# Attention with V as the stationary operand: rounded part and remainder, outputs divided and stored transposed

## Chip, cores and metric

The kernel runs on one NeuronCore of one Trainium2 chip. The metric is the device time of one execution in microseconds. The engines are TensorE (PE, with its weight loads as PEld), VectorE (DVE), ScalarE (ACT), GpSimd (POOL) and SyncE (SP, which only issues DMAs).

## What is computed

One decoder layer over x of shape (2, 1024, 256): causal self-attention with 16 heads of 64, cross-attention to a context of 154 rows with 16 heads of 16, and a feed-forward part with one shared and eight routed experts (the best two per token). Each part sits behind a layer norm and is added to x. The change is in the first part:

```
q = einsum('bse,hed->bhsd', x, Wq) + bq;  k, v likewise        # h = 16, d = 64, e = 256
scores = einsum('bhsd,bhtd->bhst', q, k) / sqrt(64), causal mask
attn = softmax(scores);  out = einsum('bhst,bhtd->bhsd', attn, v)
x = x + out.reshape(B, S, 1024) @ Wo + bo
```

## The kernel before

**Stages.** The prelude (to 56 us) loads and normalizes x, turns it (xT_hi, xT_lo) and makes the parts of the first q, k and v. The attention loop follows: 16 turns, one per pair of heads p (8) and batch b (2). Then comes the tile loop over 16 tiles of 128 tokens (output projection with Wo, cross-attention, routing logits), then the FFN.

**A turn** (functions `turn` of each engine) has 16 steps s = 0..15: row block i = s // 2 (128 queries) of head h = s % 2, so P of step s has i + 1 blocks of 128 x 128, causal. Per step:

- TensorE: wait for the exponential of s; transpose P's blocks into PSUM banks tp0/tp1 (line 1238); scores of step s + 2 (1223, 1226); perhaps a slot of the next turn's projections (1208); then P times V (1255), with a block of P transposed as the stationary operand and 64 columns of V moving, both fp32.
- VectorE: copy tp0 to probT (713), row maximum of s + 2 (702), perhaps the rounded parts of the next turn's q and k (687, 692) or the copy of V (696), reciprocal of the row sum (722), and the output times it, into o_turn (726).
- ScalarE: copy tp1 to probT (1038), exponential of s + 2 (1029), perhaps take a projection from PSUM and add the bias (1023).
- GpSimd: the remainders of q and k (549, 556), of the weights once per pair (535), and the store of each finished 128 x 128 block of outputs to DRAM (572).

`chunks` says which bank a piece uses: steps with up to 4 blocks have one piece, in bank s % 2; longer ones have 4 blocks in bank 0 and the rest in bank 1. The order on each engine is written out by hand; engines meet only at semaphores. `SLOTS` holds six projections and two turnings of V, `SLOT_OF` their steps. `fresh` has two buffers, so ScalarE may take projection k only when GpSimd is through with k - 2:

```python
if k >= 2:
    act.wait_ge(lo_ready, t * QK + k - 1)
```

VectorE begins a turn with one small copy of biases at line 708, if a next turn exists.

**Behind the loop**, SyncE loads outputs by tile (420) and masks (424); TensorE transposes the outputs of a tile in two times four blocks (1332, 1339), ScalarE and VectorE copy them to oT (1090, 828), and 1350 multiplies by Wo. The remainder subtraction from PSUM that the FFN makes for its input blocks is line 922, its second matmul line 1412.

## Time and profile before

| | |
|---|---|
| Median of three runs | 1547.03 us (1540.63 to 1549.54) |
| Span of the profiled execution | 1545.1 us |
| Mean granted TensorE clock | 0.974 |
| Busy: PE, DVE, ACT, POOL | 1397.5, 1130.7, 709.9, 593.4 us |
| Attention loop | about 56 to 792 us |
| Tile loop | about 793 to 1105 us |
| FFN | about 1105 to 1545 us |

The profiled execution is one on its own; its time beyond the span is not recorded, and the median lies 1.9 us above its span. Busy times of PE overlap within its pipeline, so distances between starts tell its pace better. A wait is named by the instruction that ended it.

### The profile page before, as it was taken

The numbers are of one execution on the slowest core, as the hardware profiler recorded it, in microseconds if no ns is written. First come the engines' busy times: TensorE is split into PE (matmuls) and PEld (weight loads), VectorE is DVE, ScalarE is ACT, GpSimd is POOL, SyncE is SP. The second block draws the span as 40 slices with busy tenths as digits, with TensorE's granted clock in tenths as the row PEclk, the third lists the DMA queues.
The fourth block names the chain that finished last, engine by engine and source line by source line (L and its number), as shares of the span: only waits on it lengthen the run. The fifth ranks groups of instructions, "written<-read, shape, count | busy, mean of one in ns | idle before, by whom it ended". The sixth has DMA issues, their size and how long they took to land.

```text
span 1545.1 us, 31556 instructions
## 1 busy us (share of the span) xinstructions
PE 1397.5 (90%) x10254; PEld 1261.4 (82%) x10254; DVE 1130.7 (73%) x2435; ACT 709.9 (46%) x1557; POOL 593.4 (38%) x573
## 2 busy tenths in 40 slices
PE   4799999999999999999988999999678999999996
PEld 2688888888888888888877888888577888888896
DVE  5766666666766666766657888877556888888887
ACT  2344444544444444544434444444324555665541
POOL 4643544334445343544100101100263445555466
PEclk9899999999999999999999999998689999999998
DMA  7200000000000000000111111100334566666534
GB/s 226 66 24 11 19 15 10 20 14 20 12 10 22 10 22 12 10 12 11 44 41 35 39 39 39 54 28 7 128 128 144 191 193 203 192 201 204 193 118 140
DMA packets 88215, 112.32 MB, mean 73 GB/s; under 512 B 21458, under 2 KB 74982, under 8 KB 88038
## 3 DMA queue, kind: packets, MB, share of 16 engines
q1 hardware_dynamic: 80230, 92.81, 18.9%
q0 software_dynamic: 7936, 18.89, 3.9%
q8 instruction: 28, 0.46, 0.1%
q14 instruction: 21, 0.17, 0.0%
HBM read 82.83 MB, written 28.84 MB: 72 GB/s over the span
## 4 chain that ended last, share of the span: by engine, by line
PE 56%; DVE 22%; issue 9%; DMA 5%; ACT 4%; POOL 2%; SPq 1%; DVEq 1%; ACTq 0%; POOLq 0%
PE acc L1255 15%; PE sc L1223 6%; PE tp L1238 6%; PE acc L1208 6%; PE acc L1412 5%; DMA arena<-x_sorted 4%; DVE arena_r L915 4%; PE acc L1350 3%; DVE arena_r L692 3%; PE sc L1398 2%; DVE arena L713 2%; PE acc L1379 2%; POOL x_sorted L616 2%; DVE arena_r L875 2%; PE sc L1285 2%
## 5 line engine op out<-in xcount | busy, mean ns | idle before, releaser
L1029 ACT ACTIVATE arena<-sc,arena 128x128 f32<-128x128 f32 (+7 forms) x256 | 189.7, 741 | 324.0 <-DVE arena L702 323.9
L1255 PEld LDWEIGHTS acc<-arena 128*128 128x128 f32 x2304 | 283.0, 192 | 56.8 <-DVE arena L713 26.2
L1255 PE MATMUL acc<-arena 128*128 128x64 f32 x2304 | 297.2, 274 | 32.5 <-DVE arena L713 16.2
L702 DVE TENSOR_REDUCE arena<-sc 128x1 f32<-128x128 f32 (+7 forms) x256 | 193.3, 756 | 59.5 <-PE sc L1226 59.2
L607 POOL TENSOR_TENSOR arena_r<-arena,arena_r 128x512 fp32r<-128x512 f32 x100 | 164.9, 1667 | 179.0 <-ACT arena_r L1115 179.0
L1223 PE MATMUL sc<-arena_r 128*128 128x512 f32 (+3 forms) x768 | 200.4, 369 | 0.0
L1412 PE MATMUL acc<-arena_r 128*128 128x256 f32 x1488 | 189.9, 287 | 10.2 <-DVE arena_r L916 10.1
L1412 PEld LDWEIGHTS acc<-arena_r 128*128 128x128 f32 x1488 | 183.6, 194 | 11.7 <-issue 9.2
L726 DVE TENSOR_SCALAR arena<-acc,arena 128x64 f32<-128x64 f32 x256 | 72.7, 284 | 163.5 <-PE acc L1255 159.5
L1123 ACT ACTIVATE arena<-sc,b1T 128x256 f32<-128x256 f32 x248 | 104.1, 471 | 190.8 <-PE sc L1398 148.4
L556 POOL TENSOR_TENSOR arena_r<-arena,arena_r 64x512 fp32r<-64x512 f32 x128 | 163.4, 1276 | 62.7 <-DVE arena_r L692 57.1
L572 POOL DMA_DIRECT2D attention_out<-arena x128 | 70.3, 549 | 291.1 <-DVE arena L726 283.4
L1238 PE MATMUL tp<-ident,arena 128*128 128x128 f32 x1152 | 169.4, 274 | 1.3 <-ACT arena L1029 1.3
L915 DVE CAST arena_r<-arena 128x512 fp32r<-128x512 f32 x124 | 125.6, 1013 | 39.0 <-ACT arena L1123 38.2
L1238 PEld LDWEIGHTS tp<-ident,arena 128*128 128x128 f32 x1152 | 136.9, 153 | 1.5 <-issue 1.4
L1398 PE MATMUL sc<-arena_r 128*128 128x256 f32 x1104 | 136.5, 283 | 0.0
L1223 PEld LDWEIGHTS sc<-arena_r 128*128 128x128 f32 x768 | 125.9, 191 | 10.7
L1398 PEld LDWEIGHTS sc<-arena_r 128*128 128x128 f32 x1104 | 134.0, 192 | 0.5 <-DVE arena_r L875 0.3
L713 DVE COPY arena<-tp 128x512 f32<-128x512 f32 (+1 forms) x192 | 119.1, 621 | 9.3 <-PE tp L1238 0.9
L1208 PE MATMUL acc<-xT_hi,arena_r 128*128 128x512 f32 x384 | 115.9, 424 | 3.2 <-ACT arena L1023 2.1
L916 DVE TENSOR_TENSOR arena_r<-arena,arena_r 128x512 fp32r<-128x512 f32 x124 | 109.5, 883 | 4.3
L1038 ACT ACTIVATE arena<-tp 128x128 f32<-128x128 f32 (+1 forms) x192 | 83.3, 434 | 60.5 <-PE tp L1238 59.2
(194 smaller groups left out, 2309.3 us busy)
## 6 DMA issues: line engine op xcount, KB each, us to landing
arena<-in_L_ffn_exp_w_dram SPq DMA_DIRECT2D x23, 1024.0 KB, 5.3
arena<-in_L_ffn_exp_w_dram SPq DMA_DIRECT2D x46, 512.0 KB, 3.8
attention_out<-arena POOLq DMA_DIRECT2D x128, 64.0 KB, 1.9
arena<-attention_out SPq DMA_DIRECT2D x16, 512.0 KB, 3.7
x_sorted<-zero_rows SPq DMA_DIRECT2D x46, 128.0 KB, 2.3
arena<-x_sorted SPq DMA_DIRECT2D x23, 256.0 KB, 5.4
y_sorted<-arena SPq DMA_DIRECT2D x23, 256.0 KB, 5.4
x_sb<-in_x_dram SPq DMA_DIRECT2D x4, 512.0 KB, 6.1
```

What stands on the lines that cost most here:

```text
L556: i = pool.tensor_tensor(k_lo[b][h][rows, at], fresh[k % 2][own, :], k_hi[b][h][own, at].bitcast(F32), ALU.subtract)
L607: pool.tensor_tensor(w2_lo[:, at, :], w2_raw[:, at, :], w2_hi[:, at, :].bitcast(F32), ALU.subtract).then_inc(w2_ready, 1)
L702: v.tensor_reduce(neg_max[:, s % 2:s % 2 + 1], sc[:, (s % 2) * 1024:(s % 2) * 1024 + n], AX.X, ALU.max, negate=True).then_inc(max_done, 1)
L713: v.tensor_copy(probT[s % 2][:, t0:t0 + m, :].rearrange("p a b -> p (a b)"), tp[0][:, 0:m * P]).then_inc(turned_taken[0], 1)
L915: step(v.tensor_copy(h_hi[:, at, :], h_raw[k % 2]))
L1029: act.activation(prob[s % 2][:, 0:n], sc[:, (s % 2) * 1024:(s % 2) * 1024 + n], ACT.Exp, bias=neg_max[:, s % 2:s % 2 + 1], accum_out=row_s ...
L1208: mm = pe.matmul(acc[1][:], w[:, kind, c, :], x[:, c, tokens], start=(i == 0), stop=(i == len(terms) - 1))
L1223: pe.matmul(sc[:, at + n0:at + n0 + w], q_parts[b][h][:, i * P:(i + 1) * P], k[b][h][:, n0:n0 + w], start=(r == 0), stop=(r == 1 and not l ...
L1238: tr = pe.transpose(tp[k][:, r * P:(r + 1) * P], prob[h][:, (t0 + r) * P:(t0 + r + 1) * P], ident[:])
L1255: mm = pe.matmul(acc[0][:, 0:DH], probT[h][:, r, :], v_pair[b][:, r, h * DH:(h + 1) * DH], start=(r == 0), stop=(r == i))
L1398: mm = pe.matmul(sc[:, k * BLK:(k + 1) * BLK], w[:, c, at], x(c), start=(i == 0), stop=(i == len(terms) - 1))
L1412: mm = pe.matmul(acc[tt][:, 0:D], h[:, k, rows], w[:, k, :], start=(k == 0 and i == 0), stop=(k == FJ - 1 and i == 2))
```

## The change

P times V is turned round. V is split by VectorE (`value_parts`) into a rounded part and a remainder, 64 columns each, side by side as a stationary operand of 128 columns. The transposed P is split too: ScalarE rounds each piece out of PSUM (`high_probabilities`), VectorE subtracts (`low_probabilities`). TensorE (`weigh_values`) works in eight units per turn, one per pair of row blocks and head; each accumulates up to 256 columns of queries for both halves in acc0, which come out transposed (head dimension down, queries across). One half is P times V's rounded part, the other P times its remainder: ScalarE copies one half to the other's partitions (`lower_output`), VectorE adds (`take_output`). Unit n runs at the head of step 2n + 3; the last two run at the end of the turn with the transpose of the row inverses between them.

The division moves to the end: one reciprocal per turn, turned by TensorE, sent to DRAM and read back spread over 64 partitions by SyncE, and multiplied by GpSimd during the next turn (`scale_turn`); SyncE stores the turn's outputs whole. GpSimd also takes over the rounded parts of q and k (`parts`). In the tile loop the outputs arrive transposed by a strided load, so the eight transposes and two copies are gone. Buffers move: w_pair and fresh into wo_sb, o_turn and inv_b into x_sb, so Wo and x are loaded (again) at the end of the loop; in the FFN the routed rows, b2_all and the gathered rows lie in wo_sb and the context's buffers, and b2 is loaded later. The kernel's descriptor space for dynamic DMAs is set to 8192.

```diff
-        v_pair = [region(TB, P) for _ in range(2)]
+        wo_flat = wo_sb[:].rearrange("p j d -> p (j d)")
...
+        x_halves = [x_sb[:, i * TB // 2:(i + 1) * TB // 2, :].rearrange("p a d -> p (a d)") for i in range(4)]
+        o_turn, inv_b = x_halves[0::2], x_halves[1::2]
...
+        probT_hi, probT_lo = [[region_r(TB, 2 * P) for _ in range(2)] for _ in range(2)]
+        v_parts = [region_r(TB, 2 * P) for _ in range(2)]
...
+        y_got = [context[:, 0:RING * D].rearrange("p (t d) -> p t d", d=D), wo_sb[:]]
+        x3_rows = y_got
+        b2_all = wo_sb
...

         SLOTS = [("q", 0, 0), ("q", 1, 1), ("k", 0, 2), ("k", 1, 3), ("v", 0, 4), ("turn", 0, 0), ("v", 1, 5), ("turn", 1, 1)]
         UNITS, QK, HALVES = 6, 4, 2
-        SLOT_OF = {0: 0, 2: 1, 4: 2, 6: 3, 7: 4, 9: 5, 11: 6, 13: 7}
+        SLOT_OF = {0: 0, 2: 1, 4: 2, 6: 3, 8: 4, 10: 5, 12: 6, 14: 7}
         SPLIT_AT = 12
+        SCALE_AT = 8
+        PV_UNITS = TB
+        UNIT_OF = {s: (s - 3) // 2 for s in range(3, STEPS - 1, 2)}
...
-            sp.dma_start(wo_sb[:], wo.rearrange("(j p) d -> p j d", p=P)).then_inc(w_in, 16)
...
-            with sp.Fori(0, NP - 1) as p:
-                sp.wait_ge(w_lo_ready, p + 1)
-                load_pair(p + 1)
+            def spread_inverses(t, b):
+
+                sp.wait_ge(inv_rows_ready, t + 1)
+                sp.dma_start(inv_dram[b], inv_rows[b][0:2 * TB, :]).then_inc(inv_stored, 16)
+                sp.wait_ge(inv_stored, t * 16 + 16)
+                sp.wait_ge(o_scaled, t - 1 + FREE_2)
+                for h in range(2):
+                    sp.dma_start(inv_b[b][half_rows[h], :].rearrange("d (i s) -> d i s", s=P),
+                                 inv_dram[b].rearrange("(i h) s -> h i s", h=2)[h].partition_broadcast(DH)
+                                 ).then_inc(inv_in, 16)
+
+            def store_turn(p, t, b):
+
+                sp.wait_ge(o_scaled, t + 1 + FREE_2)
+                sp.dma_start(o_dram[ds(p, 1), :, b * S:(b + 1) * S].rearrange("a d s -> (a d) s"), o_turn[b]
+                             ).then_inc(o_stored, 16)
...
+                if behind:
+                    spread_inverses(it - 1, 1 - b)
+                    store_turn(p + b - 1, it - 1, 1 - b)
...
             def load_outputs(t, u):
-                sp.dma_start(o_tile[u], o_dram[ds(t * P, P), :]).then_inc(o_staged[u], 16)
+                sp.dma_start(oT[u], o_dram.rearrange("r d t -> d r t")[:, :, ds(t * P, P)]).then_inc(o_staged[u], 16)
...
+            sp.dma_start(wo_sb[:], wo.rearrange("(j p) d -> p j d", p=P)).then_inc(w_in, 16)
+            sp.wait_ge(o_stored, 16 * (TURNS - 1) + 16 * FREE_2)
+            sp.dma_start(x_sb[:, 0:TB, :], xf[:, 0:TB, :]).then_inc(x_again[0], 16)
             for u in range(2):
...
+            sp.wait_ge(o_taken, TURNS * PV_UNITS + FREE)
+            spread_inverses(TURNS - 1, 1)
+            store_turn(NP - 1, TURNS - 1, 1)
+            sp.wait_ge(o_stored, 16 * TURNS + 16 * FREE_2)
+            sp.dma_start(x_sb[:, TB:NT, :], xf[:, TB:NT, :]).then_inc(x_again[1], 16)
...
-                    sp.wait_ge(first_turned, t + 1 + FREE_2)
+                    sp.wait_ge(y_done, t + 1)
                     load_outputs(t + 2, u)
...
+            sp.dma_start(b2_all[:], eb2.rearrange("e d -> (e d)").partition_broadcast(P)
+                         .rearrange("p (e d) -> p e d", d=D)).then_inc(b2_in, 16)
...
+                if what not in "qk":
+                    return
+                nth = t * HALVES + half + 1
+                pool.wait_ge(fresh_ready, t * UNITS + k + 1)
...
+                new, hi, lo = fresh[k % 2], *((q_parts[b], q_parts[b]) if what == "q" else (k_hi[b], k_lo[b]))
+                own, other = half_rows, half_rows[::-1]
+                for h in range(2):
+                    i = pool.tensor_copy(hi[h][own[h], at], new[own[h], :])
+                if what == "k":
+                    i.then_inc(k_hi_own, 1)
+                    pool.wait_ge(k_hi_own, nth)
+                    pool.sem_inc(parts_begun, 1)
                     for h in range(2):
...
+                        i = pool.tensor_copy(hi[h][other[h], at], new[own[h], :])
...
+                pool.wait_ge(hi_ready, t * QK + k + 1)
                 if what == "k":
                     for h in range(2):
-                        own = half_rows[h]
...
+                        i = pool.tensor_tensor(lo[h][own[h], at], new[own[h], :], hi[h][own[h], at].bitcast(F32), ALU.subtract)
+                    i.then_inc(k_lo_own, 1)
+                    pool.wait_ge(k_lo_own, nth)
+                for h in range(2):
+                    i = pool.tensor_tensor(lo[h][other[h], at], new[own[h], :], hi[h][own[h], at].bitcast(F32), ALU.subtract)
+                i.then_inc(lo_ready, 1)
+                pool.wait_ge(lo_ready, t * QK + k + 1)
...
+                pool.wait_ge(inv_in, t * 32 + 32)
+                pool.wait_ge(o_taken, t * PV_UNITS + PV_UNITS + FREE)
+                pool.tensor_tensor(o_turn[b], o_turn[b], inv_b[b], ALU.mult).then_inc(o_scaled, 1)
...
                     if next_turn and s in SLOT_OF:
-                        low_parts(it + 1, 1 - b, SLOT_OF[s])
+                        parts(it + 1, 1 - b, SLOT_OF[s])
+                    if behind and s == SCALE_AT:
+                        scale_turn(it - 1, 1 - b)
...
-                    if s % 2:
-                        pool.wait_ge(o_taken, it * STEPS + s + 1 + FREE)
-                        pool.dma_start(o_dram[b * S + s // 2 * P:b * S + (s // 2 + 1) * P, ds(p * P, P)],
-                                       o_turn[b][:, s // 2, :]).then_inc(o_stored, 16)
...
-            def high_parts(t, b, slot):
...
-                if what == "q":
-                    for h in range(2):
-                        i = v.tensor_copy(q_parts[b][h][half_rows[h], at], fresh[k % 2][half_rows[h], :])
-                    i.then_inc(hi_ready, 1)
-                if what == "k":
-                    for h in range(2):
-                        for rows in half_rows:
...
+                if what != "turn":
+                    return
+                v.wait_ge(v_turned, t * HALVES + k + 1)
+                new = acc[1][:].rearrange("p (j h d) -> p j h d", j=4, h=2)
+                at = v_parts[b][:, half * 4:half * 4 + 4, :].rearrange("p j (g d) -> p j g d", d=DH)
+                step(v.tensor_copy(at[:, :, 0::3, :], new))
+                v.tensor_tensor(at[:, :, 1:3, :], new, at[:, :, 0::3, :].bitcast(F32), ALU.subtract).then_inc(v_taken, 1)
...
+            def low_probabilities(it, s):
+
+                i, h = s // 2, s % 2
+                for k, t0, m in chunks[s]:
+                    v.wait_ge(hi_taken[k], it * FILLS + fills[s][k])
+                    at = slice(i % 2 * P, (i % 2 + 1) * P)
+                    v.tensor_tensor(probT_lo[h][:, t0:t0 + m, at], tp[k][:, 0:m * P].rearrange("p (a b) -> p a b", b=P),
+                                    probT_hi[h][:, t0:t0 + m, at].bitcast(F32), ALU.subtract).then_inc(turned_taken[k], 1)
...
+            def take_output(it, b, n):
+
+                own, _ = unit_rows(n)
+                v.wait_ge(o_low_done, it * PV_UNITS + n + 1)
+                if n == 0:
+                    v.wait_ge(o_stored, it * 16 - 16 + 16 * FREE_2)
+                v.tensor_tensor(o_turn[b][own, n // 2 * 2 * P:(n // 2 + 1) * 2 * P], acc[0][own, 0:2 * P], o_low[own, :],
+                                ALU.add).then_inc(o_taken, 1)
+
...
-                    for k, t0, m in chunks[s]:
-                        if k == 0:
-                            v.wait_ge(turned[0], it * FILLS + fills[s][0])
-                            v.tensor_copy(probT[s % 2][:, t0:t0 + m, :].rearrange("p a b -> p (a b)"),
-                                          tp[0][:, 0:m * P]).then_inc(turned_taken[0], 1)
+                    if s in UNIT_OF:
+                        take_output(it, b, UNIT_OF[s])
+                    if s == STEPS - 1:
+                        v.wait_ge(exp_done, it * STEPS + STEPS)
+                        v.reciprocal(row_inv[b], row_sum[b]).then_inc(inv_ready, 1)
+                    low_probabilities(it, s)
                     if s + 2 < STEPS:
                         row_max(it, s + 2)
                     elif next_turn:
                         row_max(it + 1, s + 2 - STEPS)
                     if next_turn and s - 1 in SLOT_OF:
-                        high_parts(it + 1, 1 - b, SLOT_OF[s - 1])
-                    v.wait_ge(exp_done, it * STEPS + s + 1)
-                    step(v.reciprocal(row_inv[:, s:s + 1], row_sum[:, s:s + 1]))
-                    v.wait_ge(pv_done, it * STEPS + s + 1)
-                    if s == 0:
-                        v.wait_ge(o_free, it + FREE_2 - 1)
-                    v.tensor_scalar(o_turn[b][:, s // 2, (s % 2) * DH:(s % 2 + 1) * DH],
-                                    acc[0][:, 0:DH], row_inv[:, s:s + 1], None, ALU.mult).then_inc(o_taken, 1)
+                        value_parts(it + 1, 1 - b, SLOT_OF[s - 1])
+                for n in (PV_UNITS - 2, PV_UNITS - 1):
+                    take_output(it, b, n)
...
-                            v.wait_ge(first_turned, ahead.t + 1 + FREE_2)
-                            v.tensor_copy(oT[:, 0:4, :].rearrange("p a b -> p (a b)"), acc[1][:]).then_inc(first_taken, 1)
...
+            def high_probabilities(it, s):
+
+                i, h = s // 2, s % 2
+                for k, t0, m in chunks[s]:
+                    act.wait_ge(turned[k], it * FILLS + fills[s][k])
+                    act.activation(probT_hi[h][:, t0:t0 + m, i % 2 * P:(i % 2 + 1) * P],
+                                   tp[k][:, 0:m * P].rearrange("p (a b) -> p a b", b=P), ACT.Copy).then_inc(hi_taken[k], 1)
+
...
+            def lower_output(it, n):
+
+                own, other = unit_rows(n)
+                act.wait_ge(pv_done, it * PV_UNITS + n + 1)
+                return act.activation(o_low[own, :], acc[0][other, 0:2 * P], ACT.Copy)
...
-                    for k, t0, m in chunks[s]:
-                        if k == 1:
-                            act.wait_ge(turned[1], it * FILLS + fills[s][1])
-                            act.activation(probT[s % 2][:, t0:t0 + m, :].rearrange("p a b -> p (a b)"),
-                                           tp[1][:, 0:m * P], ACT.Copy).then_inc(turned_taken[1], 1)
+                    if s in UNIT_OF:
+                        lower_output(it, UNIT_OF[s]).then_inc(o_low_done, 1)
+                    high_probabilities(it, s)
                     if s + 2 < STEPS:
-                        softmax(it, s + 2)
+                        softmax(it, b, s + 2)
...
+                lower_output(it, PV_UNITS - 2).then_inc(o_low_done, 1)
+                act.wait_ge(pv_done, it * PV_UNITS + PV_UNITS)
+                act.activation(inv_rows[b][0:2 * TB, :], acc[0][0:2 * TB, 2 * P:3 * P], ACT.Copy).then_inc(inv_rows_ready, 1)
+                lower_output(it, PV_UNITS - 1).then_inc(o_low_done, 1)
...
-                        act.wait_ge(second_turned, ahead.t + 1)
-                        act.activation(oT[:, 4:8, :].rearrange("p a b -> p (a b)"), tp[1][:], ACT.Copy
...
+            def weigh_values(it, b, n):
+
+                pair_of, h = n // 2, n % 2
+                if n == 0:
+                    pe.wait_ge(v_taken, it * HALVES + HALVES)
+                pe.wait_ge(o_taken, it * PV_UNITS + n + FREE)
+                for k in range(2):
+                    pe.wait_ge(turned_taken[k], it * FILLS + fills[4 * pair_of + 2 + h][k] + FREE)
+                last = 2 * pair_of + 1
+                for r in range(last + 1):
+                    cols = slice(0 if r < last else P, 2 * P)
+                    for part in (probT_hi, probT_lo):
+                        mm = pe.matmul(acc[0][:, cols], v_parts[b][:, r, h * P:(h + 1) * P], part[h][:, r, cols],
+                                       start=(r == 0 and part is probT_hi), stop=(r == last and part is probT_lo))
+                mm.then_inc(pv_done, 1)
...
+                    if s in UNIT_OF:
+                        weigh_values(it, b, UNIT_OF[s])
...
-                    for k, t0, m in chunks[s]:
-                        pe.wait_ge(turned_taken[k], it * FILLS + fills[s][k] + FREE)
-                        for r in range(t0, t0 + m):
-                            mm = pe.matmul(acc[0][:, 0:DH], probT[h][:, r, :], v_pair[b][:, r, h * DH:(h + 1) * DH],
-                                           start=(r == 0), stop=(r == i))
-                    mm.then_inc(pv_done, 1)
+                weigh_values(it, b, PV_UNITS - 2)
+                pe.wait_ge(inv_ready, it + 1)
+                pe.wait_ge(o_taken, it * PV_UNITS + PV_UNITS - 1 + FREE)
+                pe.transpose(acc[0][0:2 * TB, 2 * P:3 * P], row_inv[b], ident[:])
+                weigh_values(it, b, PV_UNITS - 1)
...
-                elif q == 2 and ahead.real:
-                    pe.wait_ge(o_staged[ahead.odd], ahead.half * 16 + 16)
...
-                        pe.wait_ge(y_taken, near.t + 1)
-                    for r in range(4):
-                        tr = pe.transpose(acc[1][:, r * P:(r + 1) * P], o_tile[ahead.odd][:, r * P:(r + 1) * P], ident[:])
...
                         pe.wait_ge(xn3_ready, last.t + 1)
...
-                        pe.wait_ge(first_taken, ahead.t + 1)
+                        pe.wait_ge(o_staged[ahead.odd], ahead.half * 16 + 16)
+                        if last.real:
+                            pe.wait_ge(y2_taken, last.t + 1)
+                        elif near.real:
+                            pe.wait_ge(y_taken, near.t + 1)
...
+                            mm = pe.matmul(acc[1][:, 0:D], oT[ahead.odd][:, r, :], wo_sb[:, r, :], start=(r == 0), stop=(r == J - 1))
...
+    nc = _bacc.Bacc("TRN2", target_bir_lowering=False, num_devices=1, dynamic_dma_scratch_size=8192)
```

## Rows read from the trace of the kernel before

**Rows 1.** The page's table of engines: busy us, share of the span, instructions.

```profile
PE 1397.5 (90%) x10254; PEld 1261.4 (82%) x10254; DVE 1130.7 (73%) x2435; ACT 709.9 (46%) x1557; POOL 593.4 (38%) x573
```

**Rows 2.** Line 708 alone: count, ns min/median/max, first and last start.

```profile
L708 DVE COPY bias_now<-bias_qkv x15: 157/161/170, 55.9 to 708.0; 128x3 f32 x14, 128x3 f32<-128x3 f32 x1
```

**Rows 3.** Windows, one turn and the last: length, busy us per engine, granted clock, DMA.

```profile
289.90:336.50 46.60, 44.62 (x326) 39.26 (x326) 31.49 (x75) 21.52 (x50) 19.44 (x20) 1.00 0.04 11
...
754.50:792.90 38.40, 35.48 (x275) 31.26 (x273) 24.62 (x59) 16.72 (x40) 4.30 (x8) 1.00 0.13 42
```

**Rows 4.** Timeline of PE, end of a turn: start us, us, instruction, count.

```profile
330.44 2.00 PE L1255 MATMUL acc<-arena 128*128 128x64 f32 x16
332.27 1.04 PE L1238 MATMUL tp<-ident,arena 128*128 128x128 f32 x8
```

**Rows 5.** Timeline of PE in the FFN.

```profile
1252.89 0.66 PE L1420 MATMUL tp<-ident,arena 128*128 128x128 f32 x4 [1.34 <-DMA arena<-x_sorted]
1253.30 6.00 PE L1412 MATMUL acc<-arena_r 128*128 128x256 f32 x48
1259.13 5.92 PE L1398 MATMUL sc<-arena_r 128*128 128x256 f32 x48
```

**Rows 6.** Groups by form, 100 to 740 us: busy us, mean ns | idle before.

```profile
L556 POOL TENSOR_TENSOR arena_r<-arena,arena_r 64x512 fp32r<-64x512 f32 x112 | 142.5, 1272 | 56.6 <-DVE arena_r L692 51.7
...
L702 DVE TENSOR_REDUCE arena<-sc 128x1 f32<-128x1024 f32 x26 | 31.8, 1225 | 16.6 <-PE sc L1226 16.6
...
L1029 ACT ACTIVATE arena<-sc,arena 128x1024 f32<-128x1024 f32 x26 | 29.0, 1114 | 41.4 <-DVE arena L702 41.4
...
L1038 ACT ACTIVATE arena<-tp 128x512 f32<-128x512 f32 x41 | 24.4, 596 | 35.5 <-PE tp L1238 35.5
...
L687 DVE CAST arena_r<-arena 64x512 fp32r<-64x512 f32 x56 | 23.3, 416 | 0.4
...
L1038 ACT ACTIVATE arena<-tp 128x128 f32<-128x128 f32 x42 | 11.5, 275 | 5.5 <-PE tp L1238 4.3
...
L1029 ACT ACTIVATE arena<-sc,arena 128x128 f32<-128x128 f32 x27 | 9.9, 367 | 0.0
...
L702 DVE TENSOR_REDUCE arena<-sc 128x1 f32<-128x128 f32 x27 | 7.9, 292 | 0.0
...
L713 DVE COPY arena<-tp 128x128 f32<-128x128 f32 x14 | 4.0, 287 | 0.0
```

**Rows 7.** Groups by form in the FFN, 1110 to 1545 us.

```profile
L922 DVE TENSOR_TENSOR arena_r<-tp,arena_r 128x512 fp32r<-128x512 f32 x23 | 15.7, 684 | 6.2 <-ACT arena_r L1132 6.2
```

**Rows 8.** Timeline of the prelude.

```profile
28.43 2.05 PE L1208 MATMUL acc<-xT_hi,arena_r 128*128 128x512 f32 x4 [0.39 <-DVE xT_lo L662]
...
35.47 1.20 PE L1208 MATMUL acc<-xT_hi,arena_r 128*128 128x512 f32 x4 [0.56 <-ACT arena L1023]
...
46.56 0.69 ACT L1023 ACTIVATE arena<-acc,bias_now 128x512 f32<-128x512 f32 x1 [5.86 <-POOL arena_r L556]
```

**Rows 9.** Timeline of the transition: the first mask is used.

```profile
800.67 0.23 DVE L805 TENSOR_SCALAR arena<-arena 128x154 bf16<-128x154 int32 x1
```

**Rows 10.** Timeline of SyncE's queue: the broadcast of b2, 1024 pieces of 1 KB.

```profile
1108.38 5.60 SPq L455 DMA_DIRECT2D arena<-in_L_ffn_exp_b_dram  x1
```

**Rows 11.** DMA issues: count, KB each, median us from issue to landing.

```profile
attention_out<-arena POOLq DMA_DIRECT2D x128, 64.0 KB, 1.9
arena<-attention_out SPq DMA_DIRECT2D x16, 512.0 KB, 3.7
...
arena<-in_L_ffn_exp_b_dram SPq DMA_DIRECT2D x1, 1024.0 KB, 14.0
```

**Rows 12.** Timeline of the tile loop, one tile's third quarter.

```profile
945.94 0.60 PE L1332 MATMUL tp<-ident,arena 128*128 128x128 f32 x4
...
946.90 0.28 DVE L797 COPY arena<-acc 128x128 f32<-128x128 f32 x1
```

207 lines of the change are left out of this document (93 added, 114 removed).

## The prediction

> **What bounds the kernel now.** I read the page's engine table first: TensorE is busy for 90% of the span [rows 1]. A share over the whole span says little, so I cut the span by stage. VectorE's copy of the biases at line 708 runs once per turn, 15 times, from 55.9 to 708.0 us, so a turn of the attention loop (one pair of heads of one batch) lasts (708.0 - 55.9) / 14 = 46.58 us [rows 2]. The windows of one turn and of the last [rows 3] show TensorE busy 44.6 of 46.6 us in a turn at full granted clock, while VectorE has 31.5 and ScalarE 21.5. So TensorE sets the turn. Attention is 16 such turns, nearly half of the span, and the change sits there.
>
> Busy times of TensorE overlap, so I price its work by distances between starts [rows 4]. Sixteen records of P times V (8 products in fp32, two records each): 332.27 - 330.44 = 1.83 us, 0.114 each. A turn has 72 blocks of P, so P times V takes 144 x 0.114 = 16.5 us of the 44.6.
>
> **Part 1, P times V on TensorE.** V (both parts of one head side by side, 128 columns) becomes stationary, and P transposed, in two parts, moves 256 columns at a time. A unit covers two row blocks of one head: 2, 4, 6 or 8 blocks, times two parts, times two heads: 80 matmuls per turn, 16 of them only 128 wide. The nearest row is the same form in the FFN, 48 matmuls of 256 columns from 1253.30 to 1259.13, 0.1215 us each [rows 5]. 80 x 0.1215 = 9.7 us in place of 16.5. TensorE's work in a turn falls from 44.6 to 37.8 us; the small transpose of the row inverses makes it 38.0.
>
> **Part 2, the ring between ScalarE and VectorE, which decides.** Before, a piece of transposed P left PSUM by one copy, on VectorE from bank 0 and on ScalarE from bank 1, and neither waited for the other. Now ScalarE rounds each piece first (high_probabilities), then VectorE subtracts (low_probabilities, which waits for hi_taken). I read the order of the queues in a step s. ScalarE: round P(s), exponential(s+2), perhaps take a projection. VectorE: remainder of P(s), row maximum(s+2). The exponential(s+2) waits for the maximum(s+2); this stands behind the remainder(s); this waits for the rounding(s); and the rounding(s+1) stands behind the exponential(s+2). That is a ring without slack: the two engines alternate. Its length over a turn, with durations of [rows 6] and steps of 1 to 8 blocks, each size twice:
>
> - First pieces rounded on ScalarE (as line 1038, 0.275 for one block to 0.596 for four, evenly spaced): 2 x 1.74 + 8 x 0.596 = 8.2 us.
> - Remainders: a subtraction from PSUM of 512 columns took 0.684 [rows 7], a plain copy of 128 took 0.287 [rows 6]; evenly spaced, 1.94 for one to four blocks. Steps up to 4 blocks 3.9, full pieces of the longer ones 8 x 0.684 = 5.5, their second pieces 3.9: 13.2 without rounding. The second rounding of these steps hides under the first remainder.
> - Row maxima, 0.292 to 1.225: 16 x 0.76 = 12.1. Exponentials, 0.367 to 1.114: 16 x 0.74 = 11.9. Their sizes stay, but they lay under TensorE's work before.
> - ScalarE's other work in the ring: six projections taken, 0.69 each [rows 8] less 0.1 of overlap, 3.5; the new copy of half of the output rows (64 x 256, about 0.38 by line 1038's sizes, less 0.1), 8 x 0.28 = 2.2; inverses 0.2; rounding of weights 0.4.
> - Hand-overs: I allow 0.05 for each of 32 (+1.6); neighbours on one engine overlap by about 0.08, 24 times (-1.9).
>
> Sum: 8.2 + 13.2 + 12.1 + 11.9 + 6.3 + 1.6 - 1.9 = 51.4 us. VectorE's additions of outputs (8 x 0.42, by the same spacing) and the two parts of V (2 x 1.4) lie under ScalarE's half of the ring; the scaled copies and reciprocals of each step are gone.
>
> **Part 3, end of a turn.** Unit 7 waits until unit 6 is copied by ScalarE and added by VectorE, since both use acc0, and VectorE first finishes the parts of V. From the last remainder on: maximum 0.3, V parts 1.4, addition 0.4, transpose 0.2, unit 7 of 16 x 0.1215 = 1.9, drain 0.2, two ScalarE copies 0.6, then rounding and remainder of the next turn's first step, 0.7: 5.7 us, where the ring counts 2.0. So +3.7, and a turn is 55.1 us. TensorE with 38.0 idles for 17 of it, in pieces under 2 us. Against 46.6 that is +8.5, for 15 turns +128 us. The last turn, now 38.4 us [rows 3], has no projections and no scores of a next turn: 51.4 - 3.5 - 0.4 - 1.3 + 3.7 = 49.9, so +11.5.
>
> **Part 4, GpSimd.** It takes over the rounding of q and k (12 casts of 64x512 per turn, 2 per half of q, 4 per half of k) ahead of its 12 subtractions of 1.27 us [rows 6]; the output stores go to SyncE. No row shows such a cast on GpSimd. Below stands VectorE's 0.416, above GpSimd's own two-input 1.27 [rows 6]. I take 0.75: one input in place of two is nearer to half of the latter. A half of q is then 2 x (0.75 + 1.28) + 0.2 = 4.3 us, one of k 8.5. ScalarE may take v (step 8) only when the first half of k is done. By the ring this half arrives 12.2 us into the turn and step 8's take comes at 24.6, so a cast is free up to (24.6 - 12.2 - 5.4) / 4 = 1.7 us, and adds nothing in the whole range. The scaling of a turn's outputs follows k, and no compute waits for it. In the prelude nothing covers GpSimd: ScalarE's take at 46.56 waited 5.86 us for it [rows 8]. Its series from 32.1 becomes 4.3 + 4.3 + 8.5 + 8.5 = 25.6, to 57.7, where k's last half was done near 52.4: +5 (2 to 12 by the bounds).
> A page speaks against this move: the Trainium skill, "GPSIMD Engine Reference", section 4.1, has two-input elementwise work about 2x slower on GpSimd than on VectorE and one-input work at about line rate. For two inputs the trace agrees (1.27 beside 0.684 us for 512 columns). By line rate the cast would be about 0.55 us (an estimate from that page), and the sum would not change.
>
> **Part 5, around the loop.** Transition: the first mask is used at 800.67 [rows 9], 8 us after the last turn's end. Now SyncE must first send the inverses out (2, as small stores take 1.9 [rows 11]), read them back spread in 1024 pieces (a broadcast of 1024 pieces held the queue 5.6 us [rows 10]) and land (2); GpSimd scales (2.4, twice 1.27 less the fixed part), the store lands (3.7, as a load of that size [rows 11]), then x is reloaded and the mask read (3.6). With 1.1 for the last addition that is 20.4, so +12 (5 to 16). Tile loop: eight transposes per tile and two copies of them go. The transposes from 945.94 on lie beside VectorE's residual chain, which comes to prT only at 946.90 [rows 12], so I count -3 us in all (0 to -14, the latter if 0.86 counted in each tile). FFN: the biases b2 are now loaded behind the scatter; their load took 14.0 us [rows 11] and VectorE needs them some 11 after its issue: +3 (0 to 6). The descriptor space of GpSimd's DMAs is set to 8192; no row shows a limit, 0 to +5, taken as 0.
>
> **Sum.** 128 + 11.5 + 5 + 12 - 3 + 3 = +156.5 us on a span of 1545.1 gives 1701.6. The median of the runs, 1547.03, is 1.9 above the profiled span, so 1703.5 us, said as 1704.
>
> **Rivals.**
> - A, faster: the ring does not close, because pieces overlap more than I read, and TensorE stays the bound. A turn is 38.0 + 2.0 (idle as before) + 1.7 (wait between units 6 and 7) = 41.7, -4.9 x 15 = -73, the last turn -3, the rest +17: 1488 us. It decides if the ring is under 41.7 us, a fifth below its 51.4. For it: by my rows VectorE and ScalarE have only some 32 and 34 us of work each. Against: they wait for each other by program order. Chance 0.09.
> - B, the clock falls: with TensorE at 70% busy the granted clock drops to 1.2 GHz. Four projection matmuls took 2.05 us after a pause in the prelude and 1.20 once running [rows 8], so 38 us of work would be some 70 and TensorE would bind again; with half of the time so, 62.5 on average, +7.4 x 15 more: 1815 us. Against: in the FFN it went on at 0.1215 us through pauses of 1.3 us, like mine [rows 5]. The Trainium skill, "TensorE: Matmul & The Clock Gate", Part 1, has idleness throttle and activity release the clock, which would be this rival; the slow matmuls of the prelude agree. Chance 0.09.
> - C, GpSimd becomes the bound: with a cast at 2.56, twice its two-input time, k's first half ends at 34.4 instead of before 24.6, +10 per turn: about 1855 us. Chance 0.04.
> - D, it all cancels: a ring of 43 us and a cheap transition, within 0.5%. Chance 0.02.
>
> **How the numbers follow.** My forecast has 0.76. Its own range: the ring a tenth shorter is 50 us with its end (-75), with 0.1 more at each hand-over 58.3 (+48), the other terms -15 to +15: about 1635 to 1765. Leaving out A, C and B's upper half leaves out under 2 in 10. Changes within 0.5% (about 8 us) can't be told from none in this kernel. Faster 0.09, same 0.02, slower 0.89.
>
> **What would show it.** Right: a turn (start to start of VectorE's bias copy) near 55 us; TensorE near 70% busy in it, waiting mostly for ScalarE's exponential and VectorE's remainder; ScalarE waiting for the maximum and VectorE for the rounding, in each step; VectorE's addition between units 6 and 7 as a wait of TensorE. Wrong: turns near 42 us with TensorE full (A), granted clock well under 1 in the loop (B), ScalarE's takes waiting for GpSimd (C). P times V should be 80 matmuls near 0.12 us apart in every case.

## The result, and the profile after

The kernel after takes 1732.16 us (median of 4 runs, 1730.27 to 1734.48), the kernel before 1544.89 us beside it (4 runs, 1540.63 to 1549.54): a ratio of 1.121 with a 95% interval of 1.118 to 1.124, slower. The forecast was 1704 us. The profiled span is 1732.1 us against 1545.1, so 187.0 us have to be found; the forecast had 156.5.

The engine table and the first line of the chain of waits of the kernel after (answers to [rows 1]):

```profile
PE 1366.2 (79%) x9118; PEld 1199.5 (69%) x9118; DVE 1081.5 (62%) x2083; ACT 838.0 (48%) x1877; POOL 681.9 (39%) x653
...
DVE 29%; PE 24%; issue 18%; ACT 16%; POOL 5%; DMA 5%; DVEq 1%; ACTq 1%; SPq 1%; POOLq 0%
```

TensorE is no longer the engine that is always busy, and no other one is either: the chain is shared by VectorE, TensorE, ScalarE and "issue". That is what a ring between engines looks like in the table.

VectorE's bias copy of the kernel after, now line 787 (answers to [rows 2]), and the windows of two turns with the same program, of one in mid-loop (the window runs 0.4 us past its turn, which ends at 460.53 and lasts 56.3 us) and of the last (answers to [rows 3]; columns: window, its length, busy time and count of PE, PEld, DVE, ACT, POOL, granted clock, share of DMA, GB/s):

```profile
L787 DVE COPY bias_now<-bias_qkv x15: 157/169/171, 60.7 to 854.6; 128x3 f32 x14, 128x3 f32<-128x3 f32 x1
```
```profile
120.75:177.22 56.47, 44.30 (x264) 37.19 (x263) 29.57 (x55) 30.11 (x71) 24.97 (x25) 0.91 0.09 27
234.69:290.33 55.64, 39.88 (x263) 32.87 (x262) 29.38 (x55) 30.02 (x71) 24.97 (x25) 1.00 0.09 26
404.24:460.93 56.69, 43.03 (x264) 35.79 (x263) 29.76 (x57) 30.74 (x72) 26.76 (x26) 0.94 0.06 19
911.00:965.10 54.10, 35.59 (x203) 30.81 (x203) 26.63 (x48) 26.00 (x61) 2.36 (x1) 0.81 0.28 78
```

A turn is (854.6 - 60.7) / 14 = 56.7 us where it was 46.58, and 55.6 us in the one where the clock stayed at 1.00. Cut by stage (the last turn from 754.5 to 792.8 before and from 911.0 to 965.1 after, the first mask at 800.7 and 982.4, the 16th at 1064.7 and 1255.0), the 187 us are:

| Stage | before | after | difference | forecast |
|---|---|---|---|---|
| Prelude, to the first bias copy | 55.9 | 60.7 | +4.8 | +5 |
| 15 turns | 698.6 | 850.3 | +151.7 | +128 |
| Last turn | 38.3 | 54.1 | +15.8 | +11.5 |
| Last addition to first mask | 7.9 | 17.3 | +9.4 | +12 |
| First to 16th mask | 264.0 | 272.6 | +8.6 | -3 |
| The rest | 480.4 | 477.1 | -3.3 | +3 |

Now the ring itself. ScalarE and VectorE in two steps of 7 blocks of the kernel after (timeline; columns: start, duration, engine, line, operation, idle before it and what ended it). Line 1109 rounds, 772 takes the remainder, 763 the row maximum, 1101 the exponential, 1116 copies half of a unit, 781 adds it:

```profile
435.59 1.01 ACT L1101 ACTIVATE arena<-sc,arena 128x896 f32<-128x896 f32 x1 [1.81 <-DVE arena L763]
...
436.71 0.38 ACT L1116 ACTIVATE arena<-acc 64x256 f32<-64x256 f32 x1
437.12 0.87 ACT L1109 ACTIVATE arena_r<-tp 128x512 fp32r<-128x512 f32 x2
439.80 1.01 ACT L1101 ACTIVATE arena<-sc,arena 128x896 f32<-128x896 f32 x1 [1.81 <-DVE arena L763]
...
440.80 0.97 ACT L1109 ACTIVATE arena_r<-tp 128x512 fp32r<-128x512 f32 x2
```
```profile
437.12 0.42 DVE L781 TENSOR_TENSOR x_sb<-acc,arena 64x256 f32<-64x256 f32 x1 [1.57 <-ACT arena L1116]
437.75 1.02 DVE L772 TENSOR_TENSOR arena_r<-tp,arena_r 128x512 fp32r<-128x512 f32 x2 [0.21 <-ACT arena_r L1109]
438.69 1.08 DVE L763 TENSOR_REDUCE arena<-sc 128x1 f32<-128x896 f32 x1
```

Follow it: rounding at 437.12, remainder 437.75, maximum 438.69, exponential 439.80, next rounding 440.80. In nearly every step the exponential waited for the maximum (255 times for 256 exponentials, 352.9 us in all), and VectorE waited for ScalarE: 214 times for the rounding (189.7 us), and in the steps with a unit first for the copy, as at 437.12. The end of a turn shows TensorE's units 6 and 7 with the transposed inverses (line 1353) between them:

```profile
453.42 2.09 PE L1324 MATMUL acc<-arena_r 128*128 128x256 f32 x16
457.05 0.28 PE L1353 MATMUL acc<-ident,arena 128*16 128x128 f32 x1 [1.55 <-DVE x_sb L781]
457.25 2.08 PE L1324 MATMUL acc<-arena_r 128*128 128x256 f32 x16
```

The transposed inverses, and unit 7 behind them, waited 1.55 us for VectorE's addition of unit 6 to leave acc0. The 16 matmuls of 256 columns take 2.08 us, 0.12 each, as [rows 5] had it.

### The profile page after: what moved, and what is told of

It reads as the page before. It is cut to its first block, busy times and chain, and to the rows that moved or that the text cites. A ratio compares the mean times of both kernels' runs of the same rounds, so it can differ in the third digit from the quotient of the medians.

```text
span 1732.1 us, 29019 instructions
## 1 busy us (share of the span) xinstructions
PE 1366.2 (79%) x9118; PEld 1199.5 (69%) x9118; DVE 1081.5 (62%) x2083; ACT 838.0 (48%) x1877; POOL 681.9 (39%) x653
## 4 chain that ended last, share of the span: by engine, by line
DVE 29%; PE 24%; issue 18%; ACT 16%; POOL 5%; DMA 5%; DVEq 1%; ACTq 1%; SPq 1%; POOLq 0%
DVE arena L763 10%; DVE arena_r L772 6%; ACT arena_r L1109 6%; PE acc L1497 4%; PE acc L1324 4%; ACT arena L1101 4%; DMA arena<-x_sorted 4%; PE acc L1435 3%; DVE arena_r L989 3%; ACT arena L1116 3%; PE acc L1464 2%; ACT wo_sb L1095 2%; POOL x_sorted L686 2%; DVE arena_r L949 2%; PE tp L1339 1%
## 5 line engine op out<-in xcount | busy, mean ns | idle before, releaser
L1101 ACT ACTIVATE arena<-sc,arena 128x128 f32<-128x128 f32 (+7 forms) x256 | 189.8, 742 | 352.9 <-DVE arena L763 352.9
L772 DVE TENSOR_TENSOR arena_r<-tp,arena_r 128x512 fp32r<-128x512 f32 (+3 forms) x384 | 202.5, 554 | 191.3 <-ACT arena_r L1109 189.7
L1339 PE MATMUL tp<-ident,arena 128*128 128x128 f32 x1152 | 199.1, 303 | 151.8 <-DVE arena_r L772 120.3
L1324 PEld LDWEIGHTS acc<-arena_r 128*128 128x128 f32 x1280 | 177.9, 205 | 73.3 <-DVE arena_r L772 57.8
L1324 PE MATMUL acc<-arena_r 128*128 128x256 f32 (+1 forms) x1280 | 186.5, 296 | 51.4 <-DVE arena_r L772 49.4
L1306 PE MATMUL sc<-arena_r 128*128 128x512 f32 (+3 forms) x768 | 214.5, 390 | 0.1
L609 POOL CAST arena_r<-wo_sb 64x512 fp32r<-64x512 f32 x128 | 78.1, 610 | 345.4 <-ACT wo_sb L1095 332.5
L781 DVE TENSOR_TENSOR x_sb<-acc,arena 64x256 f32<-64x256 f32 x128 | 54.0, 422 | 242.8 <-ACT arena L1116 242.8
L1497 PEld LDWEIGHTS acc<-arena_r 128*128 128x128 f32 x1488 | 184.7, 195 | 9.9 <-issue 7.5
L1109 ACT ACTIVATE arena_r<-tp 128x512 fp32r<-128x512 f32 (+3 forms) x384 | 173.8, 487 | 7.0 <-PE tp L1339 4.3
L624 POOL TENSOR_TENSOR arena_r<-wo_sb,arena_r 64x512 fp32r<-64x512 f32 x128 | 162.9, 1273 | 8.8
L989 DVE CAST arena_r<-arena 128x512 fp32r<-128x512 f32 x124 | 125.3, 1011 | 38.3 <-ACT arena L1207 37.7
L1306 PEld LDWEIGHTS sc<-arena_r 128*128 128x128 f32 x768 | 137.8, 208 | 14.2 <-DVE xT_lo L732 0.3
L1483 PEld LDWEIGHTS sc<-arena_r 128*128 128x128 f32 x1104 | 134.0, 192 | 0.4 <-DVE arena_r L949 0.3
```

The lines of the kernel that those rows point to most:

```text
L624: i = pool.tensor_tensor(lo[h][other[h], at], new[own[h], :], hi[h][own[h], at].bitcast(F32), ALU.subtract)
L772: v.tensor_tensor(probT_lo[h][:, t0:t0 + m, at], tp[k][:, 0:m * P].rearrange("p (a b) -> p a b", b=P), probT_hi[h][:, t0:t0 + m, at].bitca ...
L989: step(v.tensor_copy(h_hi[:, at, :], h_raw[k % 2]))
L1101: act.activation(prob[s % 2][:, 0:n], sc[:, (s % 2) * 1024:(s % 2) * 1024 + n], ACT.Exp, bias=neg_max[:, s % 2:s % 2 + 1], accum_out=row_s ...
L1109: act.activation(probT_hi[h][:, t0:t0 + m, i % 2 * P:(i % 2 + 1) * P], tp[k][:, 0:m * P].rearrange("p (a b) -> p a b", b=P), ACT.Copy).the ...
L1306: pe.matmul(sc[:, at + n0:at + n0 + w], q_parts[b][h][:, i * P:(i + 1) * P], k[b][h][:, n0:n0 + w], start=(r == 0), stop=(r == 1 and not l ...
```

## Experiments

All are edits to the kernel after unless said, and the cuts of code are shortened where they have "...". Each is one execution unless a count is given; "turn" is the mean of 14, from bias copy to bias copy.

### 1. The order of VectorE

```diff
-                    low_probabilities(it, s)
                     if s + 2 < STEPS:
                         row_max(it, s + 2)
                     elif next_turn:
                         row_max(it + 1, s + 2 - STEPS)
+                    low_probabilities(it, s)
```

> Edit to the changed kernel: on VectorE the row maximum of step s+2 stands ahead of the remainder of step s; TensorE and ScalarE keep their order. This cuts the ring of ScalarE and VectorE that I hold for the bound of a turn (rounding, remainder, maximum, exponential, next rounding; 56.7 us a turn in the changed kernel). Theory: the ring is cut, but in steps of 5 to 8 blocks another one closes through TensorE, since the transposes of step s+1 need both banks back, hence the remainder of step s, and the scores of step s+3 stand behind them: transposes 1.0, scores 1.2, maximum 1.2, remainder 1.1, hand-overs 0.4, and the projection or the unit between (1.6), some 6 us where a step of 8 blocks now takes 4.1 to 5.2. Steps up to 4 blocks get shorter, long ones longer: a turn of 52 to 60 us, total 1665 to 1780, with ScalarE's waits for the maximum now ended by TensorE's scores. Rival (the order of VectorE alone is what costs): a turn near 45 us, total 1550. Rival (TensorE's clock, or GpSimd, is what costs): a turn of 56 to 57 us, unchanged.

Measured: 1658.2 us, a turn of 51.5. Two calls moved past each other bring 74 us. The theory's numbers were a little too high (52 to 60, from 1665), but its second ring shows in the waits from 120 to 700 us (columns: instruction, what it waited for, us in total, times, longest); the first two lines are the kernel after, the others this one:

```profile
ACT arena L1101 <- DVE arena L763: 226.8, 166, 2.0
...
PE tp L1339 <- DVE arena_r L772: 74.0, 45, 2.5
```
```profile
ACT arena L1101 <- DVE arena L763: 121.8, 124, 1.6
...
DVE arena L763 <- PE sc L1309: 87.6, 102, 2.1
PE tp L1339 <- DVE arena_r L772: 75.3, 46, 2.1
```

ScalarE's wait halves, the maximum now waits for scores, which it never did before, and TensorE's transposes wait for the remainder as long as ever (75.3 beside 74.0 us).

### 2. The order of TensorE as well

```diff
                     pe.wait_ge(exp_done, it * STEPS + s + 1)
+                    if s + 2 < STEPS:
+                        scores(it, b, s + 2)
+                    elif next_turn:
+                        scores(it + 1, 1 - b, s + 2 - STEPS)
                     for k, t0, m in chunks[s]:
...
                         tr.then_inc(turned[k], 1)
-                    if s + 2 < STEPS:
-                        scores(it, b, s + 2)
-                    elif next_turn:
-                        scores(it + 1, 1 - b, s + 2 - STEPS)
```

> Edit to the changed kernel: as e1_max_first, and TensorE issues the scores of step s+2 ahead of the transposes of step s. No arithmetic is added or taken away. Theory (the ring in program order sets the turn): both rings are open; what is left is TensorE's own 38 us of work, some 3 us at the end of the turn where unit 7 waits for unit 6's addition, and pieces of waiting for remainders: a turn of 44 us (41 to 48), so 1732 - 15 x 12.7 - 8 = about 1533 us (1490 to 1600). Rival, GpSimd's split bounds the turn: unchanged at 56 to 57 us, with ScalarE's takes waiting for GpSimd. Rival, the slow clock binds (TensorE at 1.2 GHz half of the time): a turn over 50 us with a granted clock no better than 0.94.

Measured: 1590.8 us, a turn of 48.0, at the edge of the range: 141 us of the 187 come back by order alone. The turn fell by 8.7 us, 4 less than I expected. What stays are TensorE's waits for remainders (42.3 us at transposes, 25.5 at units from 120 to 700 us) and, new, 17.4 us in which ScalarE's take waits for GpSimd.

### 3. The end of the turn

```diff
+        def unit_bank(n):
+            return sc[:, 512:1024] if n == PV_UNITS - 1 else acc[0]
...
-                pe.wait_ge(o_taken, it * PV_UNITS + n + FREE)
+                pe.wait_ge(o_taken, it * PV_UNITS + min(n, PV_UNITS - 2) + FREE)
...
-                pe.wait_ge(o_taken, it * PV_UNITS + PV_UNITS - 1 + FREE)
-                pe.transpose(acc[0][0:2 * TB, 2 * P:3 * P], row_inv[b], ident[:])
+                pe.transpose(sc[0:2 * TB, 3 * 512:3 * 512 + P], row_inv[b], ident[:])
```

(ScalarE's copy and VectorE's addition of unit 7 read the new bank.)

> Edit to the changed kernel: the last unit of a turn (unit 7) accumulates in the second score bank, which is free there, and the inverses are turned in the fourth, so that neither waits for VectorE's addition of unit 6. Theory: the end of a turn costs 4.3 to 5.4 us from the exponential of the next turn's step 1 to the next rounding, and 1.0 to 1.6 of it is this wait of TensorE; the rest (the drain, ScalarE's copies of inverses and output, 16 matmuls of 2.1 us) stays. A turn falls by 1.3 to 2.0 us to about 55.1, total about 1705 (1698 to 1713). If my 3.7 us for the end of the turn all came from this one wait, the turn would fall to 53 and the total to 1675. If the end of the turn does not lie on the path, nothing changes.

Measured: 1704.0 us, a turn of 55.0: the theory to 1 us. The wait for acc0 is about 1.75 us of a turn.

> Edit to the changed kernel: e2_scores_first and e3_unit7_bank together. Theory: with the rings open TensorE's work sets the turn, and its wait at the turn's end is a part of the same path, so the two gains add up: a turn of 42.3 us (40 to 46), total about 1508 us (1465 to 1570), which would be below the kernel before (1545). Rival (once the ring is open, the end of the turn is hidden behind other work): the same as e2_scores_first within 5 us.

Measured: 1561.1 us, a turn of 46.2. The gains add up (30 us on top of 1590.8), so "hidden" is refuted, but the turn is just beyond the theory's 46 and the time in the upper part of its range: 53 us above the 1508 that I expected, and still above the kernel before.

### 4. The remainder's share of the ring

```diff
-                    v.tensor_tensor(probT_lo[h][:, t0:t0 + m, at], tp[k][:, 0:m * P].rearrange("p (a b) -> p a b", b=P),
-                                    probT_hi[h][:, t0:t0 + m, at].bitcast(F32), ALU.subtract).then_inc(turned_taken[k], 1)
+                    v.tensor_tensor(probT_lo[h][:, t0, i % 2 * P:i % 2 * P + 8], tp[k][:, 0:8],
+                                    probT_hi[h][:, t0, i % 2 * P:i % 2 * P + 8].bitcast(F32), ALU.subtract).then_inc(turned_taken[k], 1)
```

TensorE takes the rounded part a second time where the remainder stood, so the outputs lack the remainder's share.

> Edit to the changed kernel: VectorE subtracts only the first 8 columns of each piece of transposed P, and TensorE multiplies the rounded part twice in place of rounded part and remainder, so the number and shapes of the matmuls and every wait stay, and the outputs lack the remainder's share. It takes most of one member out of the ring. In the turn from 404 us on, the way from the start of a remainder to the start of the row maximum summed up to 11.3 us over 16 steps; with 24 pieces at about 0.16 us it would be some 3.8. Theory (the ring sets the turn): the turn falls by about that, 7.5 us (6 to 9), to 49.2 us, total about 1612 us (1590 to 1640). Rival (TensorE with its clock sets the turn, the remainder lies beside it): 56 to 57 us, total 1725 to 1732. If VectorE's work as such were the bound, the turn would fall by all of the remainder's 12.9 us of busy time less 24 x 0.16, 9 us, to below 48.

Measured: 1609.5 us, a turn of 49.1, against 49.2 and 1612 by the ring. What a member of the ring loses, the turn loses, while VectorE was busy for only 30 of 56 us. A small part is the clock's, which was granted at 1.00 in all turns but the first here: two turns with the same program, both at 1.00, took 55.6 us in the kernel after (from 234.69) and 48.5 here (from 211.36 to 259.91), 7.1 us apart where the means are 7.6 apart.

### 5. GpSimd's casts doubled

```diff
                 for h in range(2):
+                    pool.tensor_copy(lo[h][(other if what == "q" else own)[h], at], new[own[h], :])
                     i = pool.tensor_copy(hi[h][own[h], at], new[own[h], :])
```

(and the same for k's second pair)

> Edit to the changed kernel: every rounding cast of q and k on GpSimd is done twice (once more into a place that the remainder overwrites), 12 more casts of 0.61 us per turn, 7.3 us. Theory (the ring sets the turn, GpSimd is covered; my sum had a cast free up to 1.7 us in the loop and uncovered in the prelude): a turn stays at 56.7 us within 0.3, the loop starts 7.3 us later (5 to 8), total about 1739 us (1736 to 1743). Rival (GpSimd's split bounds the turn): 4.9 to 7.3 us more in each of 15 turns, total 1805 to 1850.

Measured: 1735.9 us, the loop starts at 69.0 instead of 60.7 (a little over the 5 to 8 expected), and a turn is (862.0 - 69.0) / 14 = 56.6:

```profile
L789 DVE COPY bias_now<-bias_qkv x15: 161/169/171, 69.0 to 862.0; 128x3 f32 x14, 128x3 f32<-128x3 f32 x1
```

So GpSimd is covered in the loop and bare in the prelude. The total rose by only 3.7 us, just under the range, mostly since what is behind the 16th mask was 4.7 us shorter in this execution. No edit touches that part, and it lasted 472.4 to 477.9 us in the thirteen traces of the kernel after and its edits. One cast of its own, in the kernel after from 120 to 860 us:

```profile
L609 POOL CAST arena_r<-wo_sb x106: 604/611/617, 122.9 to 857.4; 64x512 fp32r<-64x512 f32 x106
```

### 6. Behind the loop

In f3_masks_first SyncE loads masks 0 and 1 ahead of the last `spread_inverses`, and GpSimd scales the last turn after its second rstd:

```diff
+            for u in range(2):
+                load_mask(u, u)
             spread_inverses(TURNS - 1, 1)
             store_turn(NP - 1, TURNS - 1, 1)
```

> Edit to the changed kernel, behind the last turn only: SyncE loads the first two masks ahead of the last turn's inverses and store instead of behind them, and GpSimd clears its buffers and takes the first two rstd ahead of scaling the last turn. Theory (the transition's extra is SyncE's queue: inverses out and back, scaling, store, reload of x, all ahead of the first mask): the first use of a mask comes at about 971.5 instead of 982.4 us, total about 1722 us (1719 to 1727). Rival (the reload of x or the stored outputs are what the first tile needs): it stays within 3 us of 1732.

Measured: 1726.9 us, at the edge of the range. The stage itself did what was expected. SyncE's issues in the kernel after (line 445 sends the inverses out, 456 stores the turn, 488 reloads x, 475 loads the mask) and VectorE's first mask; then VectorE's last addition and first mask in f3_masks_first:

```profile
965.12 0.33 SPq L445 DMA_DIRECT2D row_inverses<-arena  x1
...
973.70 0.36 SPq L456 DMA_DIRECT2D attention_out<-x_sb  x1
976.39 0.40 SPq L488 DMA_DIRECT2D x_sb<-in_x_dram  x1
977.14 0.36 SPq L475 DMA_DIRECT2D arena<-in_mask_Bx1xSxS_ik_dram  x1
...
982.42 0.24 DVE L880 TENSOR_SCALAR arena<-arena 128x154 bf16<-128x154 int32 x1 [11.40 <-DMA arena<-in_mask_Bx1xSxS_ik_dram]
```
```profile
967.33 0.43 DVE L781 TENSOR_TENSOR x_sb<-acc,arena 64x256 f32<-64x256 f32 x1 [3.09 <-ACT arena L1116]
...
973.61 0.23 DVE L880 TENSOR_SCALAR arena<-arena 128x154 bf16<-128x154 int32 x1
```

From the end of the last addition to the mask it is 5.9 us instead of 17.3, 11.5 less, but the last addition itself came 2.7 us later in this execution, in turns that the edit doesn't touch, and the tile loop took 1.1 us more.

### 7. The tile loop and the clock

f4_transposes_back puts eight transposes that nobody reads back into each tile:

```diff
+                elif q == 2 and ahead.real:
+                    pe.wait_ge(o_staged[ahead.odd], ahead.half * 16 + 16)
+                    if last.real:
+                        pe.wait_ge(y2_taken, last.t + 1)
+                    elif near.real:
+                        pe.wait_ge(y_taken, near.t + 1)
+                    for r in range(8):
+                        pe.transpose(acc[1][:, r % 4 * P:(r % 4 + 1) * P], oT[ahead.odd][:, r, :], ident[:])
```

> Edit to the changed kernel, in the tile loop only: TensorE turns the loaded outputs of tile t+2 in eight transposes that nobody reads, at the place where the kernel before had its eight. In the changed kernel the stretch from the first mask to the load of the first FFN weights took 312.1 us, 6.9 more than before, though work was taken out, and some tiles took 19.2 us with matmuls that slowed right after a wait of TensorE of 1.06 us where the transposes used to be. Theory (the idle left by the transposes lets the granted clock fall): the stretch shortens to 303 to 309 us although TensorE does more, all tiles near 17.7 us. Rival (the extra comes from the narrower loads of outputs, from VectorE's chain or from buffers that moved): 312 us or more, 0 to 7 above.

Measured: 1721.8 us, 10.4 less with more work. The stretch over 15 tiles, first to 16th mask, in the kernel before, the kernel after and f4_transposes_back (windows, columns as above):

```profile
800.70:1064.70 264.00, 249.03 (x1760) 218.74 (x1761) 210.17 (x604) 115.38 (x262) 23.57 (x42) 0.99 0.12 37
```
```profile
982.40:1255.00 272.60, 248.68 (x1641) 216.07 (x1642) 201.00 (x589) 106.23 (x247) 23.31 (x41) 0.93 0.13 37
```
```profile
983.00:1246.00 263.00, 248.89 (x1756) 219.20 (x1757) 200.35 (x587) 106.05 (x247) 23.25 (x41) 0.98 0.13 38
```

Granted clock 0.99, 0.93, 0.98; length 264.0, 272.6, and 1246.5 - 982.8 = 263.7. TensorE's timeline shows the fall in one tile of the kernel after:

```profile
1060.25 0.44 PE L1460 MATMUL acc<-context,arena 128*128 128x68 f32 x2 [1.06 <-DVE arena L872]
...
1061.78 0.53 PE L1382 MATMUL sc<-arena_r 128*128 128x308 f32 x2
...
1062.19 0.86 PE L1382 MATMUL sc<-arena_r 128*128 128x308 f32 x2
...
1063.76 4.56 PE L1435 MATMUL acc<-wo_sb,arena 128*128 128x256 f32 x16
```

It waited 1.06 us where eight transposes used to run (the kernel before waited 0.26 at 947.24, behind its own), and from 1062.19 on the same matmuls take 0.86 instead of 0.53, and the 16 of the output projection 4.56 us where the kernel before had 3.62: part of that stretch at the lower of the two levels (1.2 GHz), then at the upper again. Mask by mask, four tiles of the kernel after had a granted clock of 0.91 and took 1.6 to 1.7 us longer than the same tiles of f4_transposes_back, and the second, at 0.68, took 21.4 instead of 18.3 us. The other nine from the third on, at 1.00, agree to 0.1 us. In f4_transposes_back all tiles but the first ran at 1.00.

p1_fill_last_turn tries the same in attention, in the last turn alone:

```diff
+                    if not next_turn and 6 <= s < STEPS - 1:
+                        for r in range(8):
+                            pe.matmul(acc[1][:], q_parts[b][0][:, 0:P], k_hi[b][0][:, 0:512], start=True, stop=True)
```

> Edit to the changed kernel, in the last turn only: behind the scores of steps 6 to 14 TensorE runs eight matmuls of 512 columns (about 1.7 us) into a bank that is free there, so that its pauses of 1.4 to 3 us are mostly filled with work that nobody reads. In the changed kernel the last turn took 54.1 us where I had 49.9, at a granted clock of 0.81, and some steps in it were longer than the same steps of an earlier turn (rounding to rounding 2.8 where 1.5 to 1.6 stood with 12 matmuls at half speed ahead of it; 16 matmuls of unit 6 in 3.07 instead of 2.08 us). Theory (the idle of the ring lets the clock fall, and matmuls on the path pay for it): granted clock of the last turn 0.93 or more, the last turn 1.5 to 4 us shorter, 50 to 52.6 us. Rival (the clock costs nothing there, since the ring has its length from ScalarE and VectorE): the last turn 54 us or longer by up to 10, since the extra matmuls stand ahead of the transposes.

Measured: 1724.9 us. The last turn, in a window like that of [rows 3]:

```profile
911.15:963.08 51.93, 45.34 (x275) 38.34 (x275) 26.41 (x47) 25.89 (x61) 2.37 (x1) 0.97 0.28 82
```

The last turn is 51.9 instead of 54.1 us and its clock 0.97 instead of 0.81, with 9.8 us more of TensorE's busy time. So the clock costs about 2 us in this turn, or somewhat more if the extra matmuls stand in the path at places, even though TensorE is idle for a third of it: the matmuls that stand in the path are slower.

### 8. A version that beats both

f1_orders reorders VectorE once more in e4_both:

```diff
+                    if s % 2 == 0:
+                        low_probabilities(it, s)
                     if s + 2 < STEPS:
                         row_max(it, s + 2)
...
-                    low_probabilities(it, s)
+                    if s % 2:
+                        low_probabilities(it, s)
+                    if s in UNIT_OF:
+                        take_output(it, b, UNIT_OF[s])
```

> Edit to e4_both: VectorE takes the remainder ahead of the next row maximum in even steps (TensorE's next unit waits for it) and the maximum first in odd ones, and adds a unit's output behind both instead of ahead of them. In e4_both a turn is 46.2 us, and TensorE waited 1.2 to 1.7 us for remainders at the longer steps (1.73 and 1.18 us in the turn that I read), while VectorE sat 1.1 to 2.8 us at each addition of an output with a maximum queued behind it. Theory (what is left above TensorE's 38 us are waits made by the order of VectorE's queue): a turn of 44.4 us (43.2 to 45.6), total about 1533 us (1512 to 1552). Rival (each order closes some ring, and one wait takes another's place): a turn of 46 to 48 us, total 1558 to 1590.

Measured: 1559.9 us, a turn of 46.2: the rival. TensorE's waits, first in e4_both, then in f1_orders:

```profile
PE tp L1347 <- DVE arena_r L775: 49.4, 69, 1.8
PE acc L1328 <- DVE arena_r L775: 28.9, 28, 1.2
...
PE sc L1309 <- ACT arena L1104: 4.1, 14, 1.6
```
```profile
PE tp L1350 <- DVE arena_r L775: 39.7, 70, 1.4
PE acc L1331 <- DVE arena_r L775: 24.5, 28, 1.2
...
PE sc L1312 <- ACT arena L1107: 12.7, 28, 1.6
```

The waits for remainders lost 14.1 us over 14 turns, and two others took back 13.1 of it: the scores' wait for the exponential 8.6, and the projections' wait for V's parts 4.5 (9.4 to 13.9). The next one moves the units on TensorE instead:

```diff
-        SLOT_OF = {0: 0, 2: 1, 4: 2, 6: 3, 8: 4, 10: 5, 12: 6, 14: 7}
+        SLOT_OF = {0: 0, 2: 1, 4: 2, 6: 3, 9: 4, 10: 5, 12: 6, 14: 7}
...
-                    if s in UNIT_OF:
+                    if UNIT_OF.get(s, 0) % 2:
                         weigh_values(it, b, UNIT_OF[s])
...
                         tr.then_inc(turned[k], 1)
+                    if UNIT_OF.get(s, 1) % 2 == 0:
+                        weigh_values(it, b, UNIT_OF[s])
```

ScalarE's copy moves along with them, VectorE's addition goes behind the remainder for all units, and the edits of f3_masks_first and f4_transposes_back are in.

> e4_both with f3_masks_first and f4_transposes_back, and two more moves in the turn: units 0, 2 and 4 are issued behind the transposes of their step instead of ahead of them (the wait of TensorE for the remainder just ahead of them was 28.9 us over 14 turns in e4_both, 2.1 a turn), with ScalarE's copy behind its exponential and VectorE's addition behind its remainder; and the projection of the first half of v moves from step 8 to step 9, since ScalarE waited 1.5 us there for GpSimd's split of k once the turn was 46 us long. Theory (with both rings cut, what is left over TensorE's 39.7 us of busy time is waits made by the order of the queues): a turn of 43.5 us (41.5 to 45.5), so 1561 - 15 x 2.7 - 9 (tile loop) - 8 (transition) = about 1504 us (1480 to 1530), below the kernel before. Rival (one wait takes the place of another, as in f1_orders): a turn of 46 us, total 1538 to 1548, the same as the kernel before.

Measured: 1463.29 us (4 runs, 1461.65 to 1464.48), a ratio to the kernel before (1544.89) of 0.947, interval 0.944 to 0.950. It beats both, by 5.3% and by 15.5%, and comes out below my range, with a turn of 40.8 us where I had 43.5. A turn in mid-loop, and TensorE's largest waits over 14 turns:

```profile
307.75:348.28 40.53, 38.07 (x262) 32.61 (x261) 29.75 (x55) 30.54 (x72) 26.95 (x26) 1.00 0.08 26
```
```profile
PE tp L1349 <- DVE arena_r L775: 20.9, 34, 1.2
PE acc L1296 <- DVE arena_r L761: 10.9, 15, 0.7
```

TensorE is busy for 38.1 of 40.5 us at full clock. That is the 38.0 us of work that the first part of the forecast had.

Behind the loop the two edits did not add up. From the end of the last addition to the 16th mask it is 289.9 us in the kernel after, 279.6 in f3_masks_first, 281.1 in f4_transposes_back and 282.4 here. The second tile took 28.7 us, since TensorE's extra transposes waited for stored outputs, which now leave later:

```profile
742.33 1.97 PE L1438 MATMUL acc<-ident,arena 128*128 128x128 f32 x8 [6.96 <-DMA arena<-attention_out]
```

> g1_combined with the projection of the first half of v back at step 8. In g1_combined a turn is 40.6 us with TensorE busy for 38.1 of it. Theory (my rival C, GpSimd's split of k as a bound, has its place once the turn is short enough: q and k take GpSimd 24.5 us in a row, its first half of k is done some 18.5 us into a turn, and step 8 would want its buffer at about 16): ScalarE waits there for GpSimd's remainder in each turn and a turn is 1 to 3 us longer, 41.6 to 43.6 us, total 1478 to 1510 us. Rival (the wait hides behind TensorE's queue, and the late units alone made the gain): a turn of 40.6 us within 0.3, total 1459 to 1468 us.

Measured: 1509.4 us, a turn of 43.8, just beyond the theory's turn and inside its time. ScalarE's wait for GpSimd, 2.1 us in each of 15 turns, is absent from g1_combined:

```profile
ACT wo_sb L1098 <- POOL arena_r L627: 31.6, 15, 2.2
```

So of the 5.4 us a turn from e4_both to g1_combined, 3.0 are the projection's step and 2.4 the later units with their copies and additions. The 3.0 hold some clock: the granted clock was 0.96 in most turns of g3_step_8, which took 43.6 to 44.0 us, and 1.00 in three, which took 42.9.

## Why the forecast was right, and where its terms were off

The direction, the mechanism and the size held: the time lies in the forecast's own range (1635 to 1765), 28 us above the forecast. The lower end of that range does not follow from its terms: 75 and 15 off 1704 give 1614.

- **Part 1 (38.0 us of TensorE's work)**: right. 38.1 us busy in a turn of g1_combined, 0.12 us per matmul.
- **Part 2 (the ring, 51.4 us)**: right in its order, shown by experiments 1, 2 and 4. TensorE was busy for 39.9 of 55.6 us (72%) at full clock, near the 70% forecast; its pauses, forecast under 2 us, came up to 2.5. Summed over the turn from 404 us on, the legs are: rounding to remainder 9.1 us (forecast 8.2 + 0.8 of hand-overs), remainder to maximum 11.3 (13.2 - 1.3), maximum to exponential 12.5 (12.1 + 0.8), exponential to next rounding, the turn's end included, 23.4 (11.9 - 0.6 + 6.3 + 3.7 = 21.3). Only the last is long. Its mis-sized term is the copy of half of the output rows, taken as 0.28 us each: from an exponential's start to the next rounding it is 1.53 us with a copy (435.59 to 437.12) and 1.00 without (439.80 to 440.80), so 0.53 each, 1.5 us more over the six inside a turn. The copy is 0.38 long, as I had it, but it overlaps with nothing, where I had taken 0.1 off.
- **Part 3 (end of the turn, 3.7 us over the ring)**: the wait of unit 7 that I named was 1.75 us of it by experiment 3; the rest is the drain and the copies behind the last unit.
- **The clock, rival B**: I gave it 0.09 as a case of its own, half of the time at the lower level, and priced it at zero in the forecast. It came in part. Two turns with the same program took 56.5 us at a granted clock of 0.91 and 55.6 at 1.00, so 0.8 us. The cost does not follow the mean clock alone: every second turn (those that also round weights) took 56.3 us three times, at 0.94 and 0.91, and 57.1 to 57.6 three times, at the same two values. Summed over the 13 turns behind the first, what lies above the shortest turn of each kind is 6.8 us, so my estimate for the loop is some 7 us; it is 2 us in the last turn and 9 in the tile loop by experiment 7. These 18 us are the largest part of the 30.5 by which the sum fell short; the mis-sized legs of the ring are some 13 more (0.9 a turn), the first turn 3.6, and the terms of part 5 and the rest go the other way. The Trainium skill, "TensorE: Matmul & The Clock Gate", Part 1, has idleness throttle and activity release the clock; with fillers the granted clock went from 0.81 to 0.97 and from 0.93 to 0.98, which agrees.
- **Last turn (+11.5, came +15.8)**: 2 us of the 4.3 missing are the clock by experiment 7, some 1.5 by my estimate the copies, and the rest is open.
- **Part 4 (GpSimd)**: a cast takes 0.61 us where I took 0.75; "adds nothing in the loop" is shown by experiment 5, and the prelude's +5 came as +4.8. By that smaller cast the prelude should have grown by some 3.3, so part of the 4.8 lies elsewhere. The Trainium skill, "GPSIMD Engine Reference", section 4.1, says one-input work runs at about line rate there, for which I had estimated 0.55: the trace has 0.06 us more. Rival C was dead at 56.7 us a turn and came alive at 43.8.
- **Part 5**: the transition's +12 was +9.4, by the cause that I named (experiment 6). The tile loop's -3 was wrong in sign: I read from [rows 12] that the transposes lay beside VectorE's chain and so cost nothing, and took it that their removal could cost nothing either. They had kept TensorE busy; without them the clock fell (+8.6, and -8.9 when they were put back). The later load of b2 cost nothing that shows: what is behind the 16th mask is 3.3 us shorter, where I had +3, and in all thirteen traces it is 2.5 us or more below the one trace of the kernel before. Why it is shorter stays open.
- **Rival A (a turn of 41.7 us, TensorE the bound)** did not come, but it describes the kernel that the same change gives in another order: 40.5 us.

The first turn took 60.1 us (60.7 to 120.75), some 3.6 more than the others; the forecast priced all turns alike. No run tests it, but the trace shows where most of it lies. Step 1's remainder came 5.1 us after the bias copy, in the turn from 404.24 only 2.2 after it. The projection of step 0 starts 1.3 us after the bias copy there, where it starts 0.9 us before it later on (459.59 and 460.53), and its first four matmuls took 2.05 us where they take 1.19:

```profile
61.97 2.05 PE L1291 MATMUL acc<-xT_hi,arena_r 128*128 128x512 f32 x4
...
65.80 0.29 DVE L772 TENSOR_TENSOR arena_r<-tp,arena_r 128x128 fp32r<-128x128 f32 x1 [3.13 <-ACT arena_r L1109]
```
```profile
406.42 0.29 DVE L772 TENSOR_TENSOR arena_r<-tp,arena_r 128x128 fp32r<-128x128 f32 x1 [1.38 <-ACT arena_r L1109]
```

Left open: that the clock costs 0.8 us in a mid-loop turn is read from the windows above and was not tried by an experiment there.

## What to carry to other kernels

When a change makes two engines work on each piece in turn, write down the queue of each as it is issued and look for a cycle through it; the turn is the sum around that cycle, however idle each engine looks, and moving one instruction past another can be worth a large part of what the change costs. Here one swap gave back 74 us of 187, and all of g1_combined 269 us, with the same arithmetic for the result. A ring that is cut shows the next one, so cut again until one engine is full. Work that hides beside a chain is not free to remove from TensorE, if it was what kept its clock up.

## What the runs showed that I had not expected

- TensorE with more to do was faster: 263.7 against 272.6 us over 15 tiles with eight more transposes in each, 51.9 against 54.1 us in the last turn with 72 more matmuls.
- The ring's pauses, 0.6 to 2.5 us each, lower the clock only in some turns: 0.91 in the one from 120.75 and 1.00 in the one from 234.69, which has the same program. What decides between them no run here shows.
- A mask operation of VectorE that takes 0.23 us took 1.33 us in f3_masks_first, while GpSimd scaled 128 x 1024 elements, and ended as that did (989.17 + 1.33 and 988.04 + 2.37). VectorE's row, then GpSimd's:

```profile
989.17 1.33 DVE L880 TENSOR_SCALAR arena<-arena 128x154 bf16<-128x154 int32 x1
```
```profile
988.04 2.37 POOL L633 TENSOR_TENSOR x_sb<-x_sb 128x1024 f32<-128x1024 f32 x1
```
